# Writing out the compute loops of three message-passing hops, and moving one step of TensorE within them

### What is the reference?

```python
for _ in range(3):
    h = agg[head]; t = agg[tail]; rel = edge_emb[edge_type]
    left = h @ q_w
    right = jnp.tanh(rel * t @ k_w)
    att = jnp.sum(left * right, axis=1)
    e = jnp.exp(att - segment_max(att, head)[head])
    w = e / segment_sum(e, head)[head]
    msg = w[:, None] * rel * t
    agg = segment_sum(msg, head) / jnp.maximum(cnt, 1.0)[:, None]
    agg = agg / jnp.maximum(jnp.linalg.norm(agg, axis=1, keepdims=True), 1e-12)
    out = out + agg + entity_emb
```

### Which lines change?

The loops of the hops are replaced by straight code on the sync queue, VectorE, TensorE and ScalarE, for all groups of all three hops; waits are on constants. In hops 1 and 2 `weigh` moves from second to last place in TensorE's step, and ScalarE's copy of the weights gets a wait for the sums of two groups before, which has read the same buffer.

```diff
-def marked_pipeline(e, name, step, groups, depth, base, rings=(), unroll=TURN):
-    first = ceil(depth / unroll) * unroll
-    turns = (groups - first) // unroll
-    for i in range(first):
-        step(Step(e, i, groups))
-    marks = Marks(e, name, first, unroll, base, rings)
-    with e.Fori(0, turns) as turn:
-        for i in range(first, first + unroll):
-            marks.begin(i)
-            step(Step(e, i, groups, turn, unroll=unroll, turns=turns, marks=marks))
-    marks.free()
-    for i in range(first + turns * unroll, groups + depth):
+def written_out(e, step, groups, depth):
+    for i in range(groups + depth):
         step(Step(e, i, groups))
...
                         turn_products(s, 0)
-                        weigh(s, 6)
                         keys(s, 1)
                         turn_weights(s, 4)
                         attend(s, 2)
+                        weigh(s, 6)
...
                 def copy_weights(s, lag):
                     if s.live(lag):
                         s.wait_ge((s_et, done(lag)))
+                        if not first:
+                            s.wait_ge((s_sums, done(lag + 2)))
...
-                        marked_pipeline(e, f"hs{hop}", sync_hop, z.slot_groups, deep, base)
+                        written_out(e, sync_hop, z.slot_groups, deep)
...
-                        marked_pipeline(e, f"hd{hop}", vector_hop, z.slot_groups, deep, base, (row_in, kept_out) if first else ())
+                        written_out(e, vector_hop, z.slot_groups, deep)
...
-                        marked_pipeline(e, f"he{hop}", tensor_hop, z.slot_groups, deep, base, (windows_in,))
+                        written_out(e, tensor_hop, z.slot_groups, deep)
...
-                        marked_pipeline(e, f"ha{hop}", scalar_hop, z.slot_groups, deep + 2, base, () if first else (pair_in,))
+                        written_out(e, scalar_hop, z.slot_groups, deep + 2)
```

### What does the profiler show before the change?

How to read it: one execution, slowest core, us unless ns; L and a number is a source line. 1 busy time by engine, 2 the same in 40 slices (tenths; PEclk the granted TensorE clock), 3 DMA queues, 4 the chain that set the end, 5 groups by cost and what they waited for, 6 DMA issues and landing times. The chain is left out here.

```text
span 9202.0 us, 217094 instructions
## 1 busy us (share of the span) xinstructions
PE 7282.4 (79%) x47184; PEld 5517.5 (60%) x47184; DVE 6729.4 (73%) x31661; ACT 6060.7 (66%) x15300; POOL 6239.2 (68%) x6574
## 2 busy tenths in 40 slices
PE   5777777776999999999677777777767777777775
PEld 4555555555677777777555555555545555555554
DVE  7888888886788888888666666666666666666666
ACT  3888888877666666666566666666656666656664
POOL 5777777776777777777466666666636666666661
PEclk7777777777999999999899999999989999999998
DMA  3222222222777777777555555555545555555553
GB/s 86 54 54 54 54 53 54 54 53 67 224 236 235 235 235 237 234 235 235 147 167 167 168 164 166 167 167 168 165 126 163 167 166 168 167 167 164 165 167 100
DMA packets 1175127, 1392.82 MB, mean 151 GB/s; under 512 B 212603, under 2 KB 880028, under 8 KB 1174028
## 3 DMA queue, kind: packets, MB, share of 16 engines
q1 hardware_dynamic: 963382, 949.73, 32.5%
q0 software_dynamic: 210448, 433.19, 19.5%
q10 hardware_dynamic: 480, 2.48, 0.1%
HBM read 874.50 MB, written 182.91 MB: 115 GB/s over the span
## 5 line engine op out<-in xcount | busy, mean ns | idle before, releaser
L751 POOL DMA_INDIRECT tails<-node_rows,tables x4836 | 4567.3, 944 | 2199.2 <-issue 1482.4
L2210 ACT ACTIVATE att<-att,low 128x128 f32<-128x128 f32 x4992 | 1594.7, 390 | 1258.2 <-DVE low L2083 1103.7
L2161 PE MATMUL banks<-rt,weight_t 128*128 128x129 f32 x9984 | 1689.3, 302 | 598.3 <-DVE acc L2032 545.3
L2075 DVE TENSOR_TENSOR rt<-banks,tails 128x128 f32<-128x128 f32 x4992 | 1113.9, 284 | 1324.3 <-DMA tails<-node_rows,tables 1187.1
L713 POOL DMA_INDIRECT l_rows<-in_x_dram,l_idx x1664 | 1596.9, 960 | 507.2 <-issue 480.3
L2161 PEld LDWEIGHTS banks<-rt,weight_t 128*128 128x128 f32 x9984 | 1356.4, 201 | 932.7 <-issue 457.1
L2039 DVE CUSTOM_DVE_ANT_0 att<-banks,agg 128x128 f32<-128x128 f32 x4992 | 1421.1, 285 | 560.4 <-PE banks L2131 535.4
L2032 DVE SCALAR_TENSOR_TENSOR acc<-acc,fade,banks 128x129 f32 x4992 | 1736.6, 348 | 54.6 <-issue 17.4
L2146 PE MATMUL banks<-tables,k_sb 128*128 128x512 f32 x2496 | 1350.7, 624 | 8.0 <-ACT right L2188 8.0
L2131 PE MATMUL banks<-right,window 128*128 128x128 f32 x9984 | 1321.6, 275 | 0.0
L2131 PEld LDWEIGHTS banks<-right,window 128*128 128x128 f32 x9984 | 1216.2, 192 | 3.5 <-issue 2.3
(11 more groups left out here) (354 smaller groups left out, 9572.2 us busy)
## 6 DMA issues: line engine op xcount, KB each, us to landing
window<-qt SPq DMA_DIRECT2D x4992, 64.0 KB
agg<-pairs_kept SPq DMA_DIRECT2D x832, 384.0 KB
pairs_kept<-agg SPq DMA_DIRECT2D x416, 384.0 KB
rows_in<-tile_rows SPq DMA_DIRECT2D x208, 512.0 KB
tails<-node_rows,tables POOLq DMA_INDIRECT x4836
l_rows<-in_x_dram,l_idx POOLq DMA_INDIRECT x1664
node_rows<-agg SPq DMA_DIRECT2D x4, 1024.0 KB, 6.0
out_dram<-result SPq DMA_DIRECT2D x3, 1024.0 KB
```

The costliest lines, as they stand in the source:

```text
L751: e.indirect_dma_start(out=rows[:, g % TAILS, t, :], out_offset=None, in_=of, in_offset=bass.IndirectOffsetOnAxis(ap=dense_others[:, at:at ...
L2075: last = e.tensor_tensor(rt[:, g8, t, 0:z.D], of[:, t, :], tails_flat[:, bass.ds(at, z.D)], ALU.mult)
L2161: mm = s.e.matmul(bank[b_acc + t // 2][:, t % 2 * WIDE:t % 2 * WIDE + WIDE], weight_t[:, s.slot(lag, 2), t, :], rt[:, s.slot(lag, RING), t ...
L2210: last = s.e.activation(weight[:, g2, t, :], att[:, g2, t, :], ACT.Exp, scale=-1.0, bias=low[:, g8, t + 1:t + 2])
```

### How long did it take before?

| what | value |
|---|---|
| time, median of 3 runs | 9209.29 us (9195.29 to 9210.3) |
| the profiled execution: its time, its span | 9203.92 us, 9202.0 us |
| busy share of the span: PE, DVE, POOL, ACT | 79%, 73%, 68%, 66% |
| mean granted TensorE clock | 0.905 of full |
| DMA, mean | 151 GB/s |

### What was predicted before the run?

Compute engines bound hops 1 and 2 before, GpSimd's gathers after; hop 0 stays at that limit. Savings of 171 to 224 us in each of hops 1 and 2, 342 to 448 in all, taken as 360, gave 8850 us, range 8780 to 9010.

### Did it help?

The kernel now needs 5.5% less time.

The kernel after took 8695.34 us (median, 8692.69 to 8704.73) against 9207.1 us before: 0.9448 of the time, interval 0.9432 to 0.9465. In the profiled executions the span fell from 9202.0 to 8690.9 us, by 511.1 us.

The account below looks back on a forecast made before the run.

Parts of the forecast that it names:

- VectorE's stop of 5.36 us at the turn: VectorE's loop, hops 1 and 2: branch and register work, once in eight groups, 0.67 us per group, removed by written-out code.
- The sums moved to the last place free the attention: TensorE's step, hops 1 and 2: sums last ends the attention's wait, behind which VectorE's least waits 43.9 us in 400.
- GpSimd then sets the pace of hops 1 and 2: Hops 1 and 2: compute loses more than GpSimd's 40.6 us wait, leaving gathers at 1.245 to 1.278 us each.
- Hops 1 and 2 save 342 to 448 us in all, taken as 360: Bodies of 1,612 gathers fall from 2231 us to 2007 or 2060, saving 171 to 224 us per hop.
- Hop 0 doesn't change: Hop 0 already runs at GpSimd's limit, 313 gathers in 400 us, 1.278 us each; no change expected.
- Straight code must be loaded all along: Slower case, hop 0: TensorE stands 5.36 us for code once in four groups, losing 540 us, total 9390; slower 0.10.

### Why was the prediction right about the pace and wrong about the size?

The main cause of the measured outcome is the turn of VectorE's loop in hops 1 and 2, above all the code that was loaded again there: the instruction behind the branch started 3.0 to 3.4 us late, once in eight groups, with 48 packets of code in 400 us. With VectorE's loop alone written out the kernel took 8673.43 us of 9211 (0.9417, 0.9402 to 0.9433), all of the gain. With the loop left as it was and its code merely moved by 51 instructions the late start was gone, 3 packets were left, and the kernel took 8865.09 us: 346 of the 538 us.

Point by point:

- *VectorE's stop of 5.36 us at the turn is the turn itself, branch and register work, not a wait for the gathered rows; written-out code removes it.* Right in part. It was no wait for the rows, though the row named their DMA. But 3.0 to 3.4 us of it were the loading of code, and not all of the rest went: at the step of the straight code that reads the same numbers into registers VectorE still stood 1.94 us. The Trainium skill, in "Runtime: NRT & Kernel Launch", section "Instruction fetch mechanics", says that a taken branch whose target isn't in the sequencer's window of loaded code forces a fetch before execution goes on; the trace agrees for hops 1 and 2 (3.0 to 3.4 us, 48 packets), and hop 0 shows a branch of the same kind of loop that needs none (0.3 us, 4 packets).
- *The sums moved to the last place free the attention, and this takes off compute time.* Wrong. The attention was freed, but no time came off. With all loops written out the kernel took 8684.78 us with the sums second and 8695.34 with the sums last, with overlapping intervals; with the loops kept and VectorE's code moved it took 8865.09 us with the sums second and 8933.56 with the sums last; with the loops kept where they were, the sums last took 9385.72 us against 9211. In the moved loops VectorE's wait went from its least (47.5 us of 400) to its adds (55.6 us).
- *GpSimd then sets the pace of hops 1 and 2, at 1.245 to 1.278 us per gather.* Right: 315 gathers in 400 us are 1.270 us each, and it waited 1.8 us for VectorE.
- *Hops 1 and 2 save 342 to 448 us in all, taken as 360.* This is the step that failed. The sum compared only the stretch from the first to the last gather, at the old and the new rate. For that stretch it held: 362 us were measured (2228.3 to 2046.8 and 2230.7 to 2049.8). That it came so close to 360 was partly luck: the low value was taken because some stops of the compute would remain, while GpSimd hardly waited any more, and its own issue gaps were what had grown, from 87.2 us for 289 gathers to 101.9 for 315. Left out, and so put at nothing, was what comes behind the last gather. While the compute engines were slower, GpSimd ended a ring of 16 groups ahead of them (64 products were left in hop 1), and each hop ran on for 111.6 us; once they kept up (12 products left), for 42.7 and 39.8 us. That is 141 us more. Counted in steps of the compute engines, from the first gather to the end of the hop, the term would have been there.
- *Hop 0 doesn't change.* Right: it ended at 4401.3 us after 4409.3.
- *Straight code must be loaded all along, and TensorE may stand for it in hop 0, to a slower kernel.* The loading came, the stop didn't. In 400 us of hop 0 62 packets of code were loaded where there had been 4, and the gathers of hop 0 went from 2066.0 to 2075.1 us. The same section of the Trainium skill says that code in sequence streams with its loading mostly hidden; hop 0 agrees.

One part stays open. Moving the code took the late start away and left the kernel 192 us slower than with VectorE written out (8865.09 against 8673.43). Some of it shows at the turn, where VectorE stood 2.66 us in the moved loop and 1.83 us at the same step of the written-out code: over 51 turns in each of two hops about 85 us, an estimate from these two rows. The rest may be the register work of the loop's other steps; no run tried it. It goes with the backlog: in hop 1 the gathers took 2065.6 against 2048.3 us, and 103.5 against 36.6 us came behind the last, so with the moved loop GpSimd still ended about a ring ahead.

### What carries over to other kernels?

Look at the branch of every engine's loop in the sequencer's rows, and at the code queue in the same stretch: where the next instruction starts microseconds late and code packets come all along, suspect that the loop's code is loaded again, and move or write out that one engine's loop to see. Here writing out one loop of four was enough. Where a producer runs ahead through a ring, count a stage from its first transfer to its last use, since the backlog of the ring is worked off behind the last transfer. Before moving an operation to break a wait, ask which wait of the same engine takes its place.

### What did the runs show of the hardware that was not expected?

A loop's turn on VectorE cost 0.3 us or 3.0 to 3.4 us from the branch to the next start by where its code lay: 51 instructions ahead of it changed the one into the other, in hop 1, without a change to the loop. And the late start is not of fixed length: with TensorE's sums last it rose to 4.3 to 4.6 us at the same place; why stays open.
